# Three code halves added by GpSimd as 32-bit words instead of by VectorE as 16-bit words

**Profiler page.** One profiled execution on the slowest core, in us unless ns is written; L12 is line 12 of the kernel. 1 busy time (PEld: TensorE's weight loads), 2 busy tenths in 40 slices (PEclk: granted clock), 3 DMA queues, 4 the chain that ended last, 5 costly groups with the idle time before them and its releaser, 6 DMA issues.

```text
span 344.2 us, 7362 instructions
## 1 busy us (share of the span) xinstructions
PE 334.6 (97%) x2752; PEld 163.7 (48%) x2755; DVE 265.0 (77%) x620; ACT 257.7 (75%) x258; POOL 149.7 (44%) x251
## 2 busy tenths in 40 slices
PE   7999999999999999999999999999799999999995
PEld 5344443444444344444434465755455555555554
DVE  3567677777767776767777788998999999999924
ACT  4667767866776758677675777889998989889900
POOL 5221222243233234323323100147496977979870
PEclk9999999999999999999999998999999999999999
DMA  7999999999999999999999402220020000000003
GB/s 269 393 410 404 369 366 375 361 345 347 344 358 359 343 352 341 347 350 359 353 348 340 169 2 63 64 52 11 3 61 2 2 0 3 2 3 0 2 4 128
DMA packets 13977, 72.28 MB, mean 210 GB/s; under 512 B 2993, under 2 KB 4209, under 8 KB 5745
## 3 DMA queue, kind: packets, MB, share of 16 engines
q1 hardware_dynamic: 13696, 71.69, 58.1%
q10 hardware_dynamic: 240, 0.07, 0.1%
HBM read 68.60 MB, written 1.05 MB: 202 GB/s over the span
## 4 chain that ended last, share of the span: by engine, by line
PE 85%; DVE 10%; issue 2%; DMA 1%; ACT 0%; POOL 0%; SPq 0%; DVEq 0%; ACTq 0%
PE ps L883 85%; DVE signs L694 3%; DMA tiles<-in_adj 1%; DVE signs L689 1%; DVE signs L704 1%; DVE r_t L751 1%; DVE nn_t L739 1%; DVE r_t L749 1%; DVE h L704 0%; DVE nn_t L764 0%; DVE moments L773 0%; DVE xs L766 0%; DVE r_t L753 0%; DVE nn_t L742 0%; POOL rs_t L359 0%
## 5 line engine op out<-in xcount | busy, mean ns | idle before, releaser
L418 ACT ACTIVATE signs<-tiles 128x2048 fp8e4<-128x2048 f32 x64 | 121.9, 1904 | 45.2 <-DVE tiles L636 40.0
L883 PE MATMUL ps<-tiles,h 128*64 128x512 f32 x512 | 123.4, 604 | 1.0 <-DVE tiles L636 1.0
L883 PEld LDWEIGHTS ps<-tiles,h 128*64 128x64 f32 x512 | 36.2, 140 | 51.2 <-issue 38.8
L334 POOL TENSOR_TENSOR rest_f<-h 128x64 f32<-128x64 f32 x32 | 16.4, 513 | 101.0 <-PE ps L883 92.9
L883 PE MATMUL ps<-signs,rest_f 128*64 128x512 fp8e4 (+1 forms) x364 | 58.8, 379 | 0.0
L883 PE MATMUL ps<-signs,low_b 128*64 128x512 fp8e4 (+1 forms) x364 | 58.8, 379 | 0.0
L568 DVE TENSOR_SCALAR signs<-signs 128x1024 uint16<-128x1024 uint16 x64 | 27.3, 426 | 39.5 <-PE ps L883 39.4
L583 DVE TENSOR_TENSOR signs<-room_t,signs 128x1024 uint16<-128x1024 uint16 x64 | 46.4, 725 | 0.3
L470 ACT ACTIVATE signs<-signs,flag_off 128x2048 int16<-128x2048 uint8 x20 | 39.3, 1991 | 3.9 <-PE ps L883 3.7
L883 PE MATMUL ps<-signs,h 128*64 128x512 fp8e4 x256 | 38.3, 379 | 0.0
L883 PEld LDWEIGHTS ps<-signs,h 128*64 128x64 bf16 x256 | 14.3, 110 | 37.5 <-issue 36.4
(11 more groups left out here) (140 smaller groups left out, 489.8 us busy)
## 6 DMA issues: line engine op xcount, KB each, us to landing
tiles<-in_adj SPq DMA_DIRECT2D x64, 1024.0 KB, 5.2
tiles<-tiles SPq DMA_DIRECT2D x16, 128.0 KB, 2.4
out<-xs SPq DMA_DIRECT2D x4, 256.0 KB, 2.9
xs<-in_x SPq DMA_DIRECT2D x5, 192.0 KB, 8.1
cell_w<-in_wie SPq DMA_DIRECT2D x2, 48.0 KB, 6.0
cell_w<-in_whe SPq DMA_DIRECT2D x2, 48.0 KB, 6.3
cell_w<-in_whn SPq DMA_DIRECT2D x2, 48.0 KB, 6.6
xs<-in_x SPq DMA_DIRECT2D x1, 64.0 KB, 2.1
```

Source lines behind the costliest of these rows:

```text
L334: pool.tensor_tensor(rest[:, k, :], hs, top, ALU.subtract).then_inc(staged, 1)
L418: act.activation(signs[:, it * (2 * N) + u * TW:it * (2 * N) + (u + 1) * TW].bitcast(FP8), tiles[:, u * TW:(u + 1) * TW], ACT.Sign, accum_ ...
L883: return pe.matmul(dst, lhsT, rhs, start=start, stop=stop, skip_group_check=True)
```

**Timings so far.**

| what | value |
|---|---|
| median time of the runs | 346.82 us |
| profiled execution, its own time | 346.23 us |
| its span in the trace | 344.2 us |
| TensorE busy | 334.6 us (97%) |
| VectorE busy | 265.0 us (77%) |
| ScalarE busy | 257.7 us (75%) |
| GpSimd busy | 149.7 us (44%) |
| granted TensorE clock, mean | 0.995 of full speed |

**Computes.**

```python
def _L1_gnn_ref(input, adj, weight, bias):
    support = input @ weight
    mask = (adj != 0).astype(support.dtype)
    rank = jnp.cumsum(mask, axis=1)
    deg = rank[:, -1:]
    k = jnp.minimum(deg, float(MAX_NEIGH))
    pos = rank - (deg - k)
    w = mask * jnp.where(pos > 0, DECAY ** (k - pos), 0.0)
    return w @ support + bias
...
h = jnp.maximum(_layernorm(x, axis=-1), 0.0)
x = x + _L0_gnn_ref(h, adj, adj, ...)
h = jnp.maximum(_layernorm(x, axis=-1), 0.0)
x = x + _L1_gnn_ref(h, adj, ...)
```

**Patch.** The codes of the halves 11, 14 and 15 are no longer in VectorE's list. GpSimd adds them, each half as 128 x 512 words of 32 bits (four codes to a word), after its work for the stream and ahead of its first `norm`. It waits for the last `lane_coded` and for `room_ready` to reach 8, and signals a semaphore of its own, `coded_p`, on which `weigh` of these three halves waits.

```diff
-        CODED = [(n,) for n in (0, 2, 4, 6, 8, 10, 1, 3, 5, 7, 9)] + [(12, 13), (11,)]
+        CODED = [(n,) for n in (0, 2, 4, 6, 8, 10, 1, 3, 5, 7, 9)] + [(12, 13)]
         for u in range(UNITS - 2):
-            CODED += [(8 * u + 14, 8 * u + 15)] if u == 0 else [(8 * u + 12, 8 * u + 13), (8 * u + 14,), (8 * u + 15,)]
+            CODED += [] if u == 0 else [(8 * u + 12, 8 * u + 13), (8 * u + 14,), (8 * u + 15,)]
...
+        BY_GPSIMD = (11, 14, 15)
+
+        def wait_code(eng, n):
+
+            if n in BY_GPSIMD:
+                eng.wait_ge(coded_p, BY_GPSIMD.index(n) + 1)
+            else:
+                eng.wait_ge(coded, coded_by(n))
...
+            pool.wait_ge(lane_coded, 2 * S)
+            pool.wait_ge(room_ready, NCH)
+            for n in BY_GPSIMD:
+                half = signs[:, half_at(n) * TW:(half_at(n) + 1) * TW].bitcast(I32)
+                pool.tensor_tensor(half, room_t[:, n % 2 * TW:(n % 2 + 1) * TW].bitcast(I32), half, ALU.add).then_inc(coded_p, 1)
+
             for u in range(UNITS):
                 norm(u)
...
-                act.wait_ge(coded, coded_by(n))
+                wait_code(act, n)
...
-                dve.wait_ge(coded, coded_by(n))
+                wait_code(dve, n)
...
                 if u == 0:
                     code_slot(6)
-                    code(11)
                     states(2)
-                    code_slot(7)
```

More of the change, by code:

```diff
@@ L145, in fast_layers @@
         exps = stat[:, 0:2, :]
-        names = """both_step diag_loaded w_loaded cell_w_loaded bias_loaded consts bias_step
+        names = """coded_p both_step diag_loaded w_loaded cell_w_loaded bias_loaded consts bias_step
             room_clear prep rstd_step h_ready own_step small_w small_w_out signs_kept
@@ L153, in fast_layers @@
             first_norm first_normed""".split()
-        (both_step, diag_loaded, w_loaded, cell_w_loaded, bias_loaded, consts, bias_step, room_clear, prep,
+        (coded_p, both_step, diag_loaded, w_loaded, cell_w_loaded, bias_loaded, consts, bias_step, room_clear, prep,
          rstd_step, h_ready, own_step, small_w, small_w_out, signs_kept, masks_used, tiles_used, staged, moved,
```

**Predicted.** VectorE's chain from 216 us to unit 0's first product was taken as the bound. Adds holding it up by as much as 3.4 us, less 0.8 to 1.8 back, gave +1.6 to +2.6; taking +1.7 gave 348.5 us, range 346.0 to 350.2.

**Effect.** Run time went up by 1.2%.

The changed kernel takes 350.86 us (median of four runs, 350.80 to 351.87) against 346.79 us: the ratio is 1.0116, 95% interval 1.0082 to 1.0149. It is slower, by about 4 us. Single runs of the kernel before spread from 345.1 to 349.8 us over all its runs, so the parts of the loss are read inside the stage, from the first code half that follows the complete `room_t`. Ahead of it, at 202 to 210 us, TensorE's granted clock falls once in every trace, by different amounts: the two stretches of 4 us show 0.86 and 0.71 of full speed before, 0.65 and 0.50 after.

The account below looks back on a forecast made before the run.

Parts of the forecast that it names:

- VectorE has nothing to spare where the adds were put: At 216 us: two code halves take 1.29 us, GRU states follow, and TensorE already waits 0.17 us for them.
- The engines take turns, whole instruction by whole instruction: Shared SBUF access at 216 to 219 us: three adds between VectorE's five operations hold its chain up by at most 3.4 us.
- The price of an add: GpSimd at about 2.2 ns a word: 512 words about 1.1 us, three halves 3.4 us.
- a hold-up of a third of that: At 216 to 219 us, adds hold VectorE for a third of their length: net about -0.5 to +0.5 us.
- GpSimd's own work was not late for them: Adds should be over by 222 us, before GpSimd's power is wanted, so that wait is not the danger.
- What comes back: First turn: VectorE loses 0.89 and 1.42 us of work and TensorE's wait shrinks; 0.8 to 1.8 us back.
- TensorE's wait of 1.86 us for the new rows of unit 2: Shrinks as VectorE's list shortens; most of it comes back in the strongest opposite case, ending at about 345.6 us.

**Why the prediction was wrong, and where it was right.**

**The main cause.** Three GpSimd adds of 512 words a partition each held one of VectorE's operations up for about the length of an add: two code halves took 2.38 us in place of 1.29, and the first two GRU state operations 1.75 and 1.64 in place of 0.68 and 0.69. That is 3.11 us on the chain that leads to the first product of unit 0. TensorE's clock, halved behind its wait for the late states, added about 1.5 us, and about 0.8 us came back. Put into the kernel before with nothing taken from VectorE's list, the adds made it 351.11 us against 346.86; taken out of the changed kernel, they left 345.67. The measured time is 350.86 us against 346.79.

**VectorE has nothing to spare where the adds were put: right.** The prediction read that TensorE already waited for the states at that place. The wait of its weight loads grew from 0.17 us to 3.12, that of its products from none to 2.88 us.

**The engines take turns, whole instruction by whole instruction: right.** It was read from one GpSimd subtraction of 128 words, 1.39 us long, that ended just after the large add of VectorE beside it. With the adds cut into pieces of 128 words VectorE was held by 0.14 to 0.27 us at a time instead of 0.95 to 1.09, and the kernel fell to 346.64 us. The Trainium skill's page "SBUF — State Buffer", section "SBUF: two separate sides", says that the port pair that GpSimd shares with VectorE is an exclusive lock held for the whole instruction, and that an operation of VectorE with two SBUF inputs takes part in it against a GpSimd operation that reads SBUF. The hold-ups agree, and so do the operations that were not held, with an operand in PSUM (1.27 us for two of them beside the adds, 1.28 in the changed kernel with no add beside them).

**The price of an add: right.** The prediction reckoned 1.1 us for 512 words, from a float add of 2048 words in 4.55 us; the hold-ups of 0.95 to 1.09 us agree. It forecast +1.6 to +2.6 us for adds that hold VectorE for their whole length, 3.4 us, and +1.7 as its one figure, as it gave weight to a hold-up of a third of that; 3.11 was measured. The adds were over at 221.95 us, 4.80 us before GpSimd's next operation, so that GpSimd's own work was not late for them, as forecast.

**What comes back: right in kind, just under the low end.** The prediction counted 0.8 to 1.8 us for the work that leaves VectorE's list. With the three codes made by no engine, the stage from the first code half to the GRU products of unit 5 took 58.10 us against 58.86 before, 0.76 us less. TensorE's wait of 1.86 us for the new rows of unit 2, which was to shrink, did so in the changed kernel, to 0.88, but its next wait for new rows grew from 0.33 to 1.34 us: counted from the first product of unit 0, ScalarE's gates come no earlier, and VectorE stands 1.02 us waiting for them.

**What failed: TensorE's wait was counted as lost time only, with no term for its clock.** The prediction's sum ended with the hold-up less what comes back; as measured, 3.11 less 0.78 is 2.33 us, inside its +1.6 to +2.6, and its range reached to 3.4 us over the kernel before. The granted clock, which had been 1.00 there, fell to 0.50 (1.2 GHz) from 224 to 226 us behind the wait of 2.88 us, just where TensorE itself was the next to be waited for: the two groups of products behind the wait took 1.66 and 1.98 us in place of 1.10 and 1.09, and from the end of the states to the first product of unit 0 it took 1.45 us more. With twelve products of no use put into the wait the clock stayed at 1.00 and the changed kernel took 348.96 us; its stage was 1.60 us shorter (61.04 us in place of 62.64), though VectorE was held just as long. So the stage grew by 3.78 us (62.64 against 58.86): 2.94 us of hold-up (61.04 against the 58.10 without the adds) and 1.60 of clock, less the 0.76 that comes back. The clock's part put the time above the range.

**What to carry to other kernels.**

Work moved to GpSimd did not run beside VectorE's where both read their operands from SBUF: each add stopped one of VectorE's operations for about its whole length, so it matters what VectorE is doing at that moment and how long one GpSimd instruction is; cutting 512 words into four times 128 gave back all of the loss here, though it left no gain (346.64 us against 346.86). When an estimate makes TensorE wait near 3 us where it did not, price the products behind the wait at half the clock as well, and test that with idle products in the wait. And what leaves a busy engine's list returns only up to the next engine in the chain, here ScalarE.

**What the runs showed of the hardware that was not expected.**

Behind one wait of 2.88 us the granted clock fell from 1.00 to 0.50 and stayed low for about 3 us in the changed kernel; with the adds put into the kernel before, behind a wait of the same length, it stayed low for more than 6 us, and four groups of products in a row were slow (1.97, 1.98, 1.92 and 1.48 us, where the first two take 1.10 and 1.09 at full clock). Not every wait did this: where TensorE waited 0.57 us, with the adds cut into four, its products behind the wait took 1.10 us, as at full clock, and behind the waits of 1.86 us at 247 us in the kernel before and of 2.29 us at 252 us with the adds put into it the windows show 1.00. Cutting each add into four cost GpSimd itself 2.36 us: twelve adds of 128 words took 7.42 us, three of 512 took 5.06, both with the waits for VectorE in them.
